# Router rows turned by transposing transfers, a step later, and one scale of the weight halves for each four experts

## Chip, cores and metric

The kernel runs on one core of one Trainium2 chip. Its time is the device time of one execution in microseconds (us); a comparison takes the median of several executions. Engines are named as in the profile: PE is TensorE's matmul, PEld its weight load, DVE VectorE, ACT ScalarE, POOL GpSimd, SP SyncE, which only issues transfers here.

## What is computed

Input `x` is 64 x 128 tokens of 256 values. A graph layer comes first: `x = x + norm_adj @ (layernorm(x) @ weight) + bias`, with a 128 x 128 adjacency normalised by its degrees. Then a mixture of eight experts: `x = x + ffn(layernorm(x))`, where

```python
logits = xt @ Wg + bg
top_vals, top_idx = top_k(logits, 2); top_probs = softmax(top_vals)
h = silu(xt @ w1) * (xt @ w3)      # for each expert, w1 and w3: 256 x 512
y = y + g[:, None] * (h @ w2)      # w2: 512 x 256, g the token's share of the expert
```

All is float32. The kernel computes the expert products only for the two experts that a token picks.

## The kernel before

**Groups and steps.** The 8192 tokens are 16 groups (NG) of 512, four tiles of 128 (G). A step n handles group n's graph layer: the first product with the adjacency `z` (L1271, PSUM banks 0 and 1), its copy by ScalarE (L658), the second product `gnn` (L1288, banks 2 and 3), the sum with x on VectorE (`residual`, L851), its statistics and the inverse deviation (`inverse`). The second layernorm of a group and the split of its rows into two float16 halves follow: ScalarE writes the high halves (`high_parts`, L685), GpSimd the low ones (`low_parts`, L520), both into `rows`, which has three buffers.

**Routing.** TensorE turns the 16 blocks of 128 x 128 of a group's two halves by 16 transposes (`turn_rows`, L1302) into two banks; ScalarE copies one bank (L666), VectorE the other (L870) into `rows_t`; TensorE multiplies with the halves of Wg (`router`, L1320). VectorE's `route` (L876 to L903) takes logits, the top two and a one-hot; TensorE counts the picks ahead of each token (`picks_before`, L1328 to L1334); VectorE's `places` (L909 to L916) gives each token its row in the region of its expert. GpSimd's `scatter` (L539) notes the token and sends each 128 rows to two places in `routed` in DRAM, by one indirect transfer each: eight for a group.

**Tiles.** A tile is 256 rows of one expert; there are 71, of which the last four are half tiles of 128 rows. SP loads a tile by one transposing transfer into `xt` (L423) and a small one with the rows' token and margin (L428), once TensorE is through with the products of the tile two before. TensorE then does 48 products (L1416, banks 0 to 3, four parts `hc`); ScalarE silu (L637) and the high half of the result (L627); VectorE the product of both (L1131) and the low half (L1117). The 24 down products (L1387) of the tile before come behind the 48. VectorE's `tile` begins with `read_meta` (L1097 to L1101). It ends with `take_target` (L1110), then `scale_y` of the tile before (L1150) and the gate (L1142). GpSimd's `add` (L562) adds a tile's two blocks of y to `out` by indirect accumulating transfers, each tile after the one before has landed. `take_target` of tile i has to wait until the adds of all tiles up to i-2 have landed:

```python
                    dve.wait_ge(y_added, adds_before(i - 1))
                nc.vector.tensor_copy(target[:, par, 0:parts(i)], staged[:, par, 0:parts(i)]).then_inc(target_ready, 1)
```

**Order of work.** Each engine's program is written out by hand in steps, and semaphores tie them. Steps 0 to 5 are the lead: graph layers and routing alone. Steps 6 to 15 do a graph layer and two tiles each (tiles 0 and 1 in step 6, up to 18 and 19 in step 15). A last step, 16, does tiles 20 and 21, then come tiles 22 to 70 alone. In a step with tiles, before the change, TensorE turns group n-1 between its two tiles (`finish`), VectorE routes it there and has its places inside the second tile, and GpSimd's order is: low parts of n-1, the add of the last tile of the step before, scatter of n-1, the add of the first tile. SP's order is: store of h1, load of x, load of two tiles.

**Tables.** Which expert and rows a tile has is worked out on VectorE from counts of picks: an early table in step 4 (after group 2 is counted), mid tables after steps 6 and 12, and a late one after step 16 with its second part (`located`, `half_tiles`) after tile 22.

**Weights.** The 24 weight matrices are cut into two float16 halves. All are scaled by one power of two, found from a bound on the norm: TensorE squares the weights of a pair of experts at the end of steps 0 to 3 (L1346), and in step 4 VectorE takes the diagonal (L1162), the largest value (L1169) and the scales (L947 to L964). Then ScalarE makes the high halves (L696), 1.1 us each, and VectorE the low ones (L971), 1.3 us each: experts 0 and 1 in step 4, up to 5 in step 5, 5 to 7 in step 6 on VectorE. The first tile waits for all of them.

Of the kernel before, what the change touches and what calls it, by code (L numbers as in the profile page):

```python
# [41 lines left out]
def build(nc, x, adj, gnn_w, gnn_b, wg, bg, w1, w3, w2, out):  # L42
# [34 lines left out]
    PAIRS = E // PAIR  # L77
    FREE = 2
# [20 lines left out]
    with ExitStack() as ctx:  # L99
# [40 lines left out]
        w_scale = sb("w_scale", [P, 1], F32)  # L140
        silu_scale = sb("silu_scale", [P, 1], F32)
        up_scale = sb("up_scale", [P, 1], F32)
        y_scale = sb("y_scale", [P, 1], F32)
# [39 lines left out]
        expert_tmp = sb("expert_tmp", [P, 2, E], F32)  # L183
        tile_row = sb("tile_row", [P, NTP], I32)
# [69 lines left out]
        rows_turned = sem("rows_turned")  # L254
        rows_taken = [sem(f"rows_taken{i}") for i in range(2)]
# [16 lines left out]
        scale_ready = sem("scale_ready")  # L272
        counts_ready = sem("counts_ready")
# [21 lines left out]
        def phase1_steps(step, between, recount):  # L295
# [4 lines left out]
            for n in range(LEAD + 1, NG):  # L300
                step(n, n % 2, "tiles")
                if n in COUNTED[1:]:
                    recount(COUNTED.index(n))
# [6 lines left out]
        def tiles_after(engine, tile, after={}):  # L310


            for i in range(INTERLEAVED, MID):
                tile(i, i % 2)
# [28 lines left out]
        def turn_bank(n, half):  # L343

            return bank[LEAD_TURN[half] if n < LEAD else half]
# [11 lines left out]
        assert MID - INTERLEAVED - 2 >= E  # L357

# [18 lines left out]
        def _(sp):  # L377
# [53 lines left out]

            def step(n, par, kind):
# [11 lines left out]
                if kind in ("tiles", "end"):  # L444
                    for k in range(PER_STEP):
# [33 lines left out]
        def _(pool):  # L479
# [118 lines left out]
            last_rows = {INTERLEAVED + t - 1: lambda t=t: scatter(NG - 1, (NG - 1) % 2, [t]) for t in range(1, G)}  # L598
# [5 lines left out]
        def _(act):  # L604
# [18 lines left out]
            def tile(i, par, between=lambda hc: None):  # L623
# [5 lines left out]
                if not is_first(i, 2):  # L629

                    act.wait_ge(down_ready, i - 1)
                for hc in range(HC):
                    act.wait_ge(up_ready, i * HC + hc + 1)
                    if not (is_first(i) and hc < 2):
# [3 lines left out]
                                         scale=silu_scale[:, 0:1]).then_inc(silu_ready, 1)  # L638
# [899 lines left out]
```

## Time and profile before

| | |
|---|---|
| median of 3 runs | 808.77 us (806.75 to 809.05) |
| profiled execution | 803.7 us |
| its span, first to last instruction | 801.9 us |
| busy | PE 718.7 us (90%), PEld 619.7, DVE 537.8 (67%), ACT 415.3 (52%), POOL 403.7 (50%) |
| mean granted TensorE clock | 0.961 of 2.4 GHz |
| products of tiles, L1416 and L1387 | 383.1 and 192.9 us |
| DMA engines' mean busy share | 0.51 |

The kernel is in three stretches: a lead until 128.8 us, the steps with tiles until 404.7 us, and the tiles alone. A busy share is an average over all three.

### The profile page before, as it was taken

To read this page: it belongs to the slowest core of one execution; us is meant where nothing else is said; L and a number is where in the kernel's file an instruction comes from. 1 tells how busy PE (TensorE), PEld (TensorE's weight loads), DVE (VectorE), ACT (ScalarE), POOL (GpSimd) and SP (SyncE) were. 2 spreads that over 40 slices of the span, in tenths; PEclk is the share of its full clock that TensorE was granted. 3 is DMA by queue.
4 is the path that set the end of the run, shared out by engine and by line. 5 is a ranking of instruction groups with operands and counts; after the bars stand their busy time and mean duration, and the time that the engine had idled before them with its cause. 6 is when DMAs were issued, how large, how long until landed. Compare 5 with 4: busy or idle time off the path is not lost.

```text
span 801.9 us, 22611 instructions
## 1 busy us (share of the span) xinstructions
PE 718.7 (90%) x6559; PEld 619.7 (77%) x6561; DVE 537.8 (67%) x1946; ACT 415.3 (52%) x1007; POOL 403.7 (50%) x419
## 2 busy tenths in 40 slices
PE   4986455999999999999999999999999999999972
PEld 3875334788887887888788888888888888888962
DVE  4678896778777877687886656556565655656542
ACT  3767793566675766677524434343443434444431
POOL 2267342766676667566665534343443434343332
PEclk9998767899999999999999999999999999999997
DMA  8983152365554656354465555453535445353431
GB/s 283 373 323 109 65 134 74 119 125 128 149 134 96 134 127 140 85 109 102 82 122 129 112 93 75 62 80 57 81 55 78 67 66 75 57 77 56 66 48 20
DMA packets 146562, 87.52 MB, mean 109 GB/s; under 512 B 97585, under 2 KB 138162, under 8 KB 146482
## 3 DMA queue, kind: packets, MB, share of 16 engines
q1 hardware_dynamic: 120306, 50.54, 26.5%
q0 software_dynamic: 26176, 35.94, 24.4%
q8 instruction: 47, 0.77, 0.4%
q14 instruction: 33, 0.27, 0.1%
HBM read 21.88 MB, written 46.47 MB: 85 GB/s over the span
## 4 chain that ended last, share of the span: by engine, by line
DMA 25%; issue 16%; PE 11%; DVE 10%; POOL 4%; ACT 1%; POOLq 1%; DVEq 0%; ACTq 0%
DMA out_dram<-y,target 25%; PE bank L1416 6%; DVE y L1150 5%; POOL out_dram L562 3%; PE bank L1387 3%; PE bank L1288 1%; POOL routed L548 1%; DVE shared L1117 1%; DVE shared L1131 1%; PE bank L1271 1%; PE bank L1320 0%; ACT rows_t L666 0%; DVE stats L832 0%; POOL rows L520 0%; DVE h L851 0%
## 5 line engine op out<-in xcount | busy, mean ns | idle before, releaser
L1416 PE MATMUL bank<-xt,weights 128*128 128x256 f16 (+1 forms) x3408 | 383.1, 271 | 11.1 <-DVE weights L971 9.9
L1416 PEld LDWEIGHTS bank<-xt,weights 128*128 x3408 | 327.5, 98 | 54.3 <-issue 13.1
L562 POOL DMA_INDIRECT out_dram<-y,target x138 | 215.9, 1565 | 270.6 <-DVE y L1150 233.1
L637 ACT ACTIVATE silu<-bank,silu_scale 128x256 f32<-128x256 f32 (+1 forms) x284 | 131.9, 465 | 172.3 <-PE bank L1416 127.7
L1387 PE MATMUL bank<-weights,shared 128*128 x1656 | 192.9, 273 | 4.8 <-DVE shared L1117 1.8
L1387 PEld LDWEIGHTS bank<-weights,shared 128*128 128x128 f16 x1656 | 160.3, 98 | 27.6 <-issue 8.5
L627 ACT CAST shared<-shared 128x256 f16<-128x256 f32 (+1 forms) x284 | 111.8, 394 | 114.9 <-DVE shared L1131 114.6
L548 POOL DMA_INDIRECT routed<-rows,slot_index x128 | 128.4, 1003 | 57.5 <-issue 56.9
L1131 DVE SCALAR_TENSOR_TENSOR shared<-bank,up_scale,silu 128x256 f32<-128x256 f32 (+1 forms) x284 | 129.6, 473 | 22.4 <-ACT silu L637 20.2
L1117 DVE TENSOR_TENSOR shared<-shared 128x256 f16<-128x256 f32 (+1 forms) x284 | 132.9, 468 | 15.7 <-ACT shared L627 3.4
L1110 DVE CAST target<-staged 128x2 uint32<-128x2 int32 (+1 forms) x71 | 12.0, 169 | 136.0 <-DMA out_dram<-y,target 135.9
L1288 PE MATMUL bank<-gw_sb,zt 128*128 128x256 f32 x256 | 77.5, 428 | 0.0
L520 POOL TENSOR_TENSOR rows<-xn,rows 128x256 f16<-128x256 f32 x64 | 47.2, 941 | 57.0 <-ACT rows L685 56.9
L1150 DVE TENSOR_SCALAR y<-bank,gate 128x256 f32<-128x256 f32 x138 | 60.5, 478 | 8.3 <-PE bank L1387 7.9
L1288 PEld LDWEIGHTS bank<-gw_sb,zt 128*128 128x128 f32 x256 | 46.2, 201 | 12.6 <-issue 1.6
L658 ACT COPY zt<-bank 128x256 f32<-128x256 f32 x64 | 23.4, 367 | 45.6 <-PE bank L1271 44.6
L1271 PE MATMUL bank<-adj_t,xn 128*128 128x128 f32 x256 | 40.4, 295 | 6.9 <-ACT xn L619 6.8
L1271 PEld LDWEIGHTS bank<-adj_t,xn 128*128 128x128 f32 x256 | 38.6, 209 | 9.7 <-ACT xn L619 3.7
L851 DVE TENSOR_TENSOR h<-bank,xg 128x256 f32<-128x256 f32 x56 | 22.9, 415 | 27.2 <-PE bank L1288 27.2
L676 ACT ACTIVATE xn<-h,shift,inv_std 128x256 f32<-128x256 f32 x64 | 35.5, 594 | 9.8 <-DVE shift L841 9.8
L1320 PE MATMUL bank<-wg,rows_t 128*128 128x8 f16 x384 | 13.3, 167 | 27.8 <-ACT rows_t L666 20.5
L1320 PEld LDWEIGHTS bank<-wg,rows_t 128*128 128x128 f16 x384 | 11.3, 97 | 31.2 <-ACT rows_t L666 23.4
(166 smaller groups left out, 542.9 us busy)
## 6 DMA issues: line engine op xcount, KB each, us to landing
weights<-in_L_ffn_W_dram SPq DMA_DIRECT2D x24, 512.0 KB, 9.4
out_dram<-h SPq DMA_DIRECT2D x16, 512.0 KB, 3.7
xg<-in_x_dram SPq DMA_DIRECT2D x14, 512.0 KB, 5.3
out_dram<-y,target POOLq DMA_INDIRECT x138
routed<-pad_rows SPq DMA_DIRECT2D x8, 264.0 KB, 3.1
routed<-rows,slot_index POOLq DMA_INDIRECT x128, 2.5
xt<-routed SPq DMA_TRANSPOSE x71
xr<-routed SPq DMA_DIRECT2D x67, 8.0 KB
```

The costliest lines, as they stand in the source:

```text
L520: nc.gpsimd.tensor_tensor(rows16[:, n % ROWS, t, D:2 * D], xn2[:, par, t, :], rows16[:, n % ROWS, t, 0:D], ALU.subtract).then_inc(low_read ...
L548: pool.indirect_dma_start(routed, bass.IndirectOffsetOnAxis(ap=slot_index[:, n % ROWS, k, t:t + 1], axis=0), rows[:, n % ROWS, t, :], None ...
L562: pool.indirect_dma_start(out, bass.IndirectOffsetOnAxis(ap=target[:, par, c:c + 1], axis=0), y[:, par, c, :], None, compute_op=ALU.add).t ...
L627: nc.scalar.copy(hh[:, par, 0, hc, 0:width(i)], hid[:, hc, 0:width(i)]).then_inc(hid_high, 1)
L637: nc.scalar.activation(silu[:, hc % 2, 0:width(i)], bank[hc][:, 0:width(i)], ACT.Silu, scale=silu_scale[:, 0:1]).then_inc(silu_ready, 1)
L1117: nc.vector.tensor_tensor(hh[:, par, 1, hc, s], hid[:, hc, s], hh[:, par, 0, hc, s], ALU.subtract).then_inc(hid_low, 1)
L1131: nc.vector.scalar_tensor_tensor(hid[:, hc, 0:width(i)], bank[hc][:, TILE:TILE + width(i)], up_scale[:, 0:1], silu[:, hc % 2, 0:width(i)], ...
L1150: scaled = nc.vector.tensor_scalar(y[:, par, c, :], y_bank(i, par, c), gate[:, par, c:c + 1], None, ALU.mult)
L1271: mm = nc.tensor.matmul(bank[t % 2][:, c * P:(c + 1) * P], xn[:, par, t, c * P:(c + 1) * P], adj_t[:, :], start=True, stop=True)
L1288: mm = nc.tensor.matmul(o, zt[:, t % 2, c * P:(c + 1) * P], gw_sb[:, c, :], start=False, stop=(c == KC - 1))
L1387: mm = nc.tensor.matmul(y_bank(i, par, c), hh[:, par, a, hc, c * P:(c + 1) * P], halves[:, bass.ds(w + ((4 + b) * PIECE + hc * D), D)], st ...
L1416: mm = nc.tensor.matmul(bank[hc][:, side * TILE:side * TILE + width(i)], halves[:, bass.ds(w + ((2 * side + a) * PIECE + k * HID + hc * P) ...
```

## The change

Two parts.

**Rows.** In the steps with tiles, TensorE's transposes and the two copies go. In their place SP issues, behind the h1 store and the x load and ahead of the two tile loads, four transposing transfers from `rows` in SBUF to `rows_t` in SBUF (`cross_rows`), once the group's low parts are there and the router before is through. The router, route, picks, places and the scatter of a group come a step later: router(n-2) between the first z products and the first gnn product of step n; route(n-2) on VectorE between the first two sums and the next statistics; places(n-2) ahead of the first tile. GpSimd's order becomes: scatter of tiles 0 and 1 of group n-2, low parts of n-1, scatter of tiles 2 and 3, the adds. The mid tables come a step later. Step 16 does groups 14 and 15; the last places stand in tile 22, the last scatters behind tiles 22 to 28.

**Scales.** Experts 0 to 3 have one scale and 4 to 7 another, found in steps 2 and 4. The cutting is spread: two experts in each of the steps 2 to 5. A table of three scales per tile (`scales_of_tiles`, seven VectorE operations in each `located`) is added, and a copy of a tile's three scales (`take_scale`), a tile ahead.

```diff
+            def cross_rows(n):
+                sp.wait_ge(low_ready, (n + 1) * G)
+                sp.wait_ge(logits_ready, 2 * n)
+                for t in range(G):
+                    sp.dma_start_transpose(rows_t[:, t // 2, t % 2, :, :, :].rearrange("p a c n -> p (a c) n"),
+                                           rows16[:, n % ROWS, t, 0:2 * D]).then_inc(rows_crossed, 16)
...
                 if kind in ("tiles", "end"):
+                    cross_rows(n - 1)
                     for k in range(PER_STEP):
                         i, tile_par = early(n, par, k)
                         load_tile(i + 2, tile_par)
...
                 if kind == "tiles":
+                    scatter(n - 2, par, [0, 1])
                     low_parts(n - 1, 1 - par)
-                    if is_first(n, LEAD + 2):
-                        scatter(n - 2, par)
-                    else:
+                    scatter(n - 2, par, [2, 3])
+                    if not is_first(n, LEAD + 2):
 
                         i, tile_par = early(n, par, 0)
                         add(i - 1, 1 - tile_par)
-                    scatter(n - 1, 1 - par, range(G) if n + 1 < NG else [0, 1])
                     add(*early(n, par, 0))
                     return
                 if kind == "end":
                     low_parts(n - 1, 1 - par)
                     add(*early(n - 1, 1 - par, 1))
-                    scatter(n - 2, par, [2, 3])
+                    scatter(n - 2, par, [0])
                     add(*early(n, par, 0))
-                    scatter(n - 1, 1 - par, [0])
                     add(*early(n, par, 1))
...
             def lead_step(n, par):
-                cutting = n == PAIRS
+                begun = scale_begun(n)
+                k = PAIR * (n - PAIRS_SHARING)
...
+            def take_scale(i, par):
+
+                nc.vector.tensor_copy(scale_now[:, par, :], tile_scale[:, bass.ds(i, 1), :].rearrange("p n k -> p (n k)")
+                                      ).then_inc(scale_taken, 1)
...
             def step(n, par, kind):
                 if kind == "end":
-                    tile(*early(n, par, 0), before_y=lambda: take_rows(n - 1))
-                    route(n - 1, 1 - par)
-                    tile(*early(n, par, 1), midway=lambda: places(n - 1, 1 - par))
+                    tile(*early(n, par, 0), before_y=lambda: route(n - 2, par))
+                    tile(*early(n, par, 1), midway=lambda: places(n - 2, par),
+                         before_y=lambda: route(n - 1, 1 - par))
                 elif kind == "tiles":
                     first_of_kind = is_first(n, LEAD + 2)
-                    if first_of_kind:
-                        low_weights(5)
                     residual(n, par, range(0, 2))
                     if not first_of_kind:
                         inverse(n - 1, 1, std2_ready, norm2_ready)
+                        route(n - 2, par)
                     if n + 1 < NG:
                         statistics1(n + 1, 1 - par)
                     if first_of_kind:
                         places(n - 2, par)
-                        low_weights(6)
                     residual(n, par, range(2, G))
-                    if first_of_kind:
-                        low_weights(7)
                     if n + 1 < NG:
                         inverse(n + 1, 0, std1_ready, norm1_ready)
-                    tile(*early(n, par, 0), before_y=lambda: take_rows(n - 1))
-                    route(n - 1, 1 - par)
+                    if not first_of_kind:
+                        places(n - 2, par)
+                    tile(*early(n, par, 0))
                     if n == NG - 1:
                         inverse(n, 1, std2_ready, norm2_ready)
-                    tile(*early(n, par, 1), midway=lambda: places(n - 1, 1 - par))
+                    tile(*early(n, par, 1))
...
                     def before_gnn(t):
                         if t == 0 and not is_first(n, LEAD + 2):
+                            finish(n - 2)
                             banks_free(a - 1)
...
                     gnn_products(n, par, before_gnn)
                     if is_first(n, LEAD + 2):
                         pe.wait_ge(tiles_ready, 1)
+                    else:
+                        picks_before(n - 2, par)
                     tile(a, a_par, w, (n + 1) * G)
-                    w = weights_of(b)
-
-                    pe.wait_ge(hid_ready, a * HC + 2)
-                    finish(n - 1, 1 - par)
-                    tile(b, b_par, w, midway=lambda: picks_before(n - 1, 1 - par))
+                    tile(b, b_par)
```

## Rows read from the trace of the kernel before

**Rows 1.** Windows of the lead (length; busy PE, PEld, DVE, ACT, POOL; PEclk, DMA share, GB/s)

```profile
37.46:51.16 13.70, 11.59 (x133) 9.90 (x130) 8.75 (x45) 9.06 (x21) 8.78 (x14) 1.00 1.08 383
51.16:64.61 13.45, 11.58 (x132) 9.90 (x129) 10.18 (x46) 9.05 (x21) 10.39 (x16) 1.00 0.63 224
67.52:70.96 3.44, 3.02 (x21) 2.23 (x20) 3.29 (x13) 0.46 (x2) 3.42 (x6) 1.00 0.22 79
37.46:128.76 91.30, 53.93 (x458) 43.43 (x456) 75.95 (x270) 62.85 (x109) 46.70 (x64) 0.79 0.51 161
```

**Rows 2.** Timeline of PE, tiles 0 and 1 to step 7 (start, length, instruction)

```profile
128.76 6.87 PE L1416 MATMUL bank<-xt,weights 128*128 128x256 f16 x48 [9.87 <-DVE weights L971]
...
138.78 4.34 PE L1416 MATMUL bank<-xt,weights 128*128 128x256 f16 x24
...
149.55 0.26 PE L1286 MATMUL bank<-bias,ones 3*128 3x256 bf16 x1
```

**Rows 3.** Timeline of PE, step 9 to the start of step 10, and step 15's

```profile
203.62 0.26 PE L1286 MATMUL bank<-bias,ones 3*128 3x256 bf16 x1
...
217.34 1.06 PE L1302 MATMUL bank<-ident,rows 128*128 128x128 f16 x16
219.06 0.76 PE L1320 MATMUL bank<-wg,rows_t 128*128 128x8 f16 x24 [0.66 <-ACT rows_t L666]
...
228.93 0.27 PE L1286 MATMUL bank<-bias,ones 3*128 3x256 bf16 x1
...
360.32 0.27 PE L1286 MATMUL bank<-bias,ones 3*128 3x256 bf16 x1
```

**Rows 4.** Windows: step 6's products, mid table, GNN part, route, places

```profile
111.00:115.00 4.00, 3.87 (x12) 2.82 (x13) 4.00 (x5) 3.78 (x6) 0.00 (x0) 0.54 0.10 34
149.52:154.18 4.66, 3.48 (x18) 2.74 (x18) 4.11 (x23) 2.58 (x5) 3.71 (x4) 1.00 0.24 87
203.80:212.21 8.41, 8.41 (x53) 6.74 (x53) 5.37 (x24) 6.04 (x13) 6.58 (x7) 1.00 0.36 126
219.96:222.39 2.43, 2.43 (x27) 2.18 (x26) 1.97 (x19) 0.96 (x2) 1.56 (x1) 1.00 0.03 7
224.09:225.00 0.91, 0.91 (x11) 0.75 (x8) 0.81 (x6) 0.91 (x4) 0.71 (x5) 1.00 0.43 26
```

**Rows 5.** Timeline of POOL: low parts, scatters and adds

```profile
86.45 2.56 POOL L520 TENSOR_TENSOR rows<-xn,rows 128x256 f16<-128x256 f32 x4 [2.10 <-ACT rows L685]
...
210.75 1.62 POOL L562 DMA_INDIRECT out_dram<-y,target  x1 [0.30 <-issue]
...
213.70 3.32 POOL L520 TENSOR_TENSOR rows<-xn,rows 128x256 f16<-128x256 f32 x4
...
225.83 1.06 POOL L548 DMA_INDIRECT routed<-rows,slot_index  x1 [0.70 <-issue]
...
236.15 1.61 POOL L562 DMA_INDIRECT out_dram<-y,target  x1 [0.30 <-issue]
...
740.49 1.55 POOL L562 DMA_INDIRECT out_dram<-y,target  x1 [4.58 <-DVE y L1150]
```

**Rows 6.** Timeline of DVE: targets, y, and the late table's first instruction

```profile
218.31 0.17 DVE L1110 CAST target<-staged 128x2 uint32<-128x2 int32 x1 [0.32 <-DMA out_dram<-y,target]
...
405.92 0.26 DVE L1048 COPY count<-bank 128x8 f32<-128x8 f32 x1
...
746.15 0.17 DVE L1110 CAST target<-staged 128x2 uint32<-128x2 int32 x1 [2.59 <-DMA out_dram<-y,target]
746.24 0.88 DVE L1150 TENSOR_SCALAR y<-bank,gate 128x256 f32<-128x256 f32 x2
```

**Rows 7.** Timeline of SP's queue: the load of a half tile

```profile
769.59 1.22 SPq L423 DMA_TRANSPOSE xt<-routed  x1
```

**Rows 8.** Window behind that load

```profile
771.50:772.00 0.50, 0.23 (x4) 0.08 (x2) 0.50 (x4) 0.50 (x3) 0.50 (x1) 1.00 0.18 34
```

**Rows 9.** Timeline of PE: tile 24's first products

```profile
421.16 4.10 PE L1416 MATMUL bank<-xt,weights 128*128 128x256 f16 x36 [0.53 <-DVE shared L1131]
```

More of the change, by code:

```diff
@@ L77, in build @@
     PAIRS = E // PAIR
+    SCALES = 2
+    SHARING = E // SCALES
+    PAIRS_SHARING = PAIRS // SCALES
     FREE = 2
@@ L308, in early, with tiles_after @@
             return (n - (LEAD + 1)) * PER_STEP + k, ((par - (LEAD + 1)) * PER_STEP + k) % 2
-        def tiles_after(engine, tile, after={}):
+        def tiles_after(engine, tile, after={}, first_tile=None):
             for i in range(INTERLEAVED, MID):
-                tile(i, i % 2)
+                if i == INTERLEAVED and first_tile is not None:
+                    first_tile(i, i % 2)
+                else:
+                    tile(i, i % 2)
                 if i in after:
@@ L597, in _ @@
             phase1_steps(step, lambda: stored(COUNTED[0]), lambda times: stored(COUNTED[times]))
-            last_rows = {INTERLEAVED + t - 1: lambda t=t: scatter(NG - 1, (NG - 1) % 2, [t]) for t in range(1, G)}
+            last_rows = {INTERLEAVED + t - 1: lambda t=t: scatter(NG - 2, (NG - 2) % 2, [t]) for t in range(1, G)}
+            last_rows.update({INTERLEAVED + G - 1 + t: lambda t=t: scatter(NG - 1, (NG - 1) % 2, [t])
+                              for t in range(G)})
             tiles_after(pool, add, {**last_rows, MID - 1: lambda: stored(NG)})
@@ L966, in low_weights @@
             def low_weights(k):
-                to, source = k * 2 * SLOT, (k + FREE) * SLOT
+                to, source, which = k * 2 * SLOT, (k + FREE) * SLOT, k // SHARING
                 for j in range(3):
@@ L1007, in located, with scales_of_tiles @@
                                         float(2 * SLOT), ALU.min, ALU.mult).then_inc(tiles_ready, 1)
+            def scales_of_tiles(c0, c1):
+                n = c1 - c0
+                table.mark(nc.vector.tensor_scalar(tile_tmp[:, 0, 0:n], tile_expert[:, c0:c1], float(SHARING), None,
+                                                   ALU.is_lt))
+                for j, of_half in enumerate((silu_scale, up_scale, y_scale)):
+                    table.link(nc.vector.tensor_scalar(tile_tmp[:, 1, 0:n], tile_expert[:, c0:c1], float(SHARING),
+                                                       of_half[:, 1:2], ALU.is_ge, ALU.mult))
+                    table.link(nc.vector.scalar_tensor_tensor(tile_scale[:, c0:c1, j], tile_tmp[:, 0, 0:n], of_half[:, 0:1],
+                                                              tile_tmp[:, 1, 0:n], ALU.mult, ALU.add))
             def half_tiles(c0, c1):
@@ L1141, in tile @@
                 dve.wait_ge(tanh_ready, i + 1)
-                nc.vector.tensor_scalar(gate[:, par, 0:parts(i)], tanh[:, par, 0:parts(i)], 1.0, y_scale[:, 0:1], ALU.add, ALU.mult
+                nc.vector.tensor_scalar(gate[:, par, 0:parts(i)], tanh[:, par, 0:parts(i)], 1.0, scale_now[:, par, 2:3], ALU.add, ALU.mult
                                         ).then_inc(gate_ready, 1)
@@ L1183, in lead_step @@
                     wg_largest()
-                if cutting:
-                    largest()
+                if begun is not None:
+                    largest(begun)
                 residual(n, par, range(0, 2))
-                if cutting:
-                    scales()
+                if begun is not None:
+                    scales(begun)
+                if n == PAIRS:
                     dve.wait_ge(counts_ready, 1)
@@ L1200, in lead_step @@
                     cut_router()
-                if cutting:
-                    low_weights(1)
+                if k >= 0:
+                    low_weights(k + 1)
             def last_lead_step(n, par):
@@ L1250, in _, with first_alone @@
             late_table()
-            tiles_after(dve, tile, {INTERLEAVED: lambda: located(MID, NT, coef, first[:, 0:1], half_tiles)})
+            def first_alone(i, par):
+                tile(i, par, midway=lambda: places(NG - 1, (NG - 1) % 2))
+            tiles_after(dve, tile, {INTERLEAVED: lambda: located(MID, NT, coef, first[:, 0:1], half_tiles)}, first_alone)
             scale_y(NT - 1, (NT - 1) % 2)
@@ L1307, in router @@
             def router(n, half):
-                pe.wait_ge(rows_taken[half], n + 1)
+                if n < LEAD:
+                    pe.wait_ge(rows_taken[half], n + 1)
+                elif half == 0:
+                    pe.wait_ge(rows_crossed, 16 * G * (n - LEAD + 1))
                 if half == 0:
@@ L1510, in _, with last_places @@
             phase1_steps(step, lambda: None, lambda times: counts(COUNTED[times], times + 1))
-            tiles_after(pe, tile, {MID - 1: lambda: pe.wait_ge(tiles_ready, len(ENDS) + 1)})
+            def last_places():
+                picks_before(NG - 1, (NG - 1) % 2)
+                counts(NG, len(ENDS) + 1)
+            tiles_after(pe, tile, {MID - 1: lambda: pe.wait_ge(tiles_ready, len(ENDS) + 1)},
+                        lambda i, par: tile(i, par, midway=last_places))
             down(NT - 1, (NT - 1) % 2)
```

154 lines of the change are left out of this document (77 added, 77 removed).

## The prediction

> **What bounds the kernel now.** I read the stages first, then each engine in order of time, then the waits behind the orders that the change touches. Three stretches matter.
>
> The lead, steps 2 to 5 and the products of step 6, takes 91.30 us in which VectorE is busy for 75.95 [rows 1]. In the two steps without weight cutting it is busy for only 8.75 of 13.70 and 10.18 of 13.45 us. The cutting comes late: TensorE stands still for 9.87 us ahead of the first expert tile, until VectorE's last cut [rows 2].
>
> In steps 7 to 15 TensorE is the bound. One step, from the first GNN product to the next, takes 228.93 - 203.62 = 25.31 us, and TensorE hardly stops in it. Turning the rows takes from 217.34 to the router at 219.06, 1.72 us, 0.66 of it a wait for ScalarE's copy [rows 3]. Over the nine step starts from 149.55 to 360.32, eight periods with two tables among them, the stretch is 210.77 us [rows 2, 3].
>
> From tile 22 on, TensorE does one tile in about 7.9 us, and nothing in the change touches that but the first of them.
>
> **The lead.** The halves' scales are found after two pairs of experts, so cutting starts in step 2. Its 24 + 24 instructions stay the same. The idle time of VectorE in steps 2 and 3, 4.95 + 3.27 = 8.2 us, takes some. What is added is a second set of norm and scales, at most the 3.3 us in which VectorE is busy in that stretch [rows 1], and seven small operations of the early table, about 0.2 us each as their neighbours in the table are (23 instructions in 4.66 us [rows 4]): 4.7 us. Since step 6's own GNN work on VectorE, some 2 us, no longer stands ahead of the first tile, I take 8.2 - 4.7 + 2 = 5 us earlier. Ends: 0, where chains between ScalarE and VectorE eat the filled idle time, and 9.9, all of the wait. ScalarE is covered: 62.85 busy in 91.30 us.
>
> **Step 6.** No turn, copies or router between tiles 0 and 1. Tile 0's products end at 128.76 + 6.87 - 0.17 = 135.46, tile 1's begin at 138.78: 3.3 us go [rows 2]. The router's 0.76 us move behind the next step's first z products, so step 7's GNN products come 0.65 later.
>
> **Steps 7 to 15.** TensorE's own work falls by 1.72 us a step to 23.6. But the moved steps close two new loops over VectorE, GpSimd and the transfers, and both are longer than 25.3.
>
> Call P the moment at which VectorE has the slots of group n-2 in step n. Behind it stand, in GpSimd's order, two tiles of scatters, the low parts of group n-1, two more tiles of scatters, and the add of the tile that ended the step before. The step's second tile can't take its target on VectorE until that add has landed (L1109, L1110), and behind this stand the scaling of y, the gate and the whole next step of VectorE. Its price:
> - 0.83 us from the slots to the first scatter (225.00 [rows 4] to 225.83), and eight scatters to the next add, 236.15 - 225.83 = 10.32 [rows 5];
> - four low parts: 2.56 us undisturbed, 3.32 among tiles [rows 5]; I take 2.9;
> - the add until it has landed: from 740.49 [rows 5] to the target at 746.15 [rows 6], 5.66 us; among other transfers 218.31 - 210.75 = 7.56. At the place in question only one tile load is near, so 5.7;
> - target, y, gate: 1.0 us (L1110 and L1150 [rows 6] and a small one);
> - VectorE's GNN part: 8.41 us from gate to tile today, with 5.37 busy, the rest being two waits for products that will be there by then, and gaps: 5.8. Then route, 2.43, and places, 0.91, which now both stand in it [rows 4].
>
> Sum: 0.83 + 10.32 + 2.9 + 5.7 + 1.0 + 5.8 + 2.43 + 0.91 = 29.9 us, 30.0 with the copies of scales. Today the same add stands ahead of the scatters, and route and places lie inside tiles, where VectorE has room.
>
> The second loop runs over the transposing transfers: P, 0.83, four scatters 5.16, low parts 2.9, the crossing, router 0.76, VectorE from the first product to the tile 212.21 [rows 4] - 203.62 = 8.59, route 2.43, places 0.91. The crossing is four transfers of 128 rows from SP's queue. The nearest rows are a half tile's load, also 128 rows of 512: it holds the queue for 1.22 us [rows 7], and the DMA engines are back at a 0.18 share in the half microsecond that ends 2.4 us after its start [rows 8]. So 3 x 1.3 + 2.1 = 6.0. Ends: 2.1, all beside each other, and 12, if a source in SBUF doubles it. Sum: 27.6 us. Being the shorter, it only makes TensorE wait: it is through with a step after 23.6 us, so some 4 us for the crossing and 2 in the products for VectorE. After a wait of that kind its clock falls: the products from 111.1 on ran at 0.54 for four us [rows 4]. That costs about 2 us of TensorE's time, and 6 are spare.
>
> SP's other work: tile loads come behind the crossing, at about P + 15 and P + 17, and TensorE wants them two products behind the gate, at P + 24. The h1 store and x load stand ahead of it, as today. Removed from ScalarE and VectorE (one copy each a step) is time that neither lacks, and the copy of three scales per tile, some 0.1 us, lies beside products.
>
> Eight periods of 30.0 make 240. The two mid tables, hidden in part today, stand in the loop whole: 4.66 + 1.5 us each [rows 4]. Step 15 lacks the next statistics, 2.1. From the first P to the last: 240 + 12.4 - 2.1 = 250.3.
>
> **The end.** P of step 7 is 8.59 + 2.43 + 0.91 = 11.9 behind its first product. After the last P: 20.7 until the gate, the next add 3.6, low parts 2.9, crossing 6.0, router 0.8, down products 2.6, half a tile 2.7, picks and counts 0.3, gate 0.2: 39.8. From there the table and tile 23 cost what they do today from 405.92 [rows 6] to 421.16 [rows 9], 15.2, plus places 0.8 and scales 1.5: 57.3. Before, from 149.55 to 421.16 is 271.6; after, 11.9 + 250.3 + 57.3 = 319.5, so +47.9.
>
> **Sum.** 47.9 + 0.65 - 5 - 3.3 = +40.2. The profiled execution took 803.7 us (its span is 801.9) and would take 844; it lies 5.1 below the median of the three runs, 808.8, against which I forecast 849.
>
> **A rule against the change.** Four transfers of a half tile's kind turn sixteen 128 x 128 blocks in 6.0 us by the rows, and TensorE turns as many in 1.06 [rows 3]. The Trainium skill, VectorE: DVE Perf Modes, section "The three transpose paths", gives TensorE 390 ns and the DMA crossbar 1309 ns for one such block, and the rules say to take TensorE if the output may go to PSUM. By its figure, one block after another, a crossing would be 21 us, the second loop 43 and the time near 965, an estimate. As a mechanism of this kernel, each microsecond of crossing beyond 8.3 is one more in each of eight periods and in the end step; a half tile of four blocks holds the queue for 1.22 us in all, which speaks against more than a few. I give such a crossing 1 in 100.
>
> **Rivals.** (1) The loops are shorter than TensorE's work: then the change brings what it removes, -5 - 3.3 - 9 x 1.72 - 3 in the end step, + 3 for scales in the tables: 785. For it: VectorE and GpSimd are far from full, and an order in which the add or the low parts overtake the scatters would do. It decides if the first loop comes under 25.3, which needs 4.7 us out of 30, nearly all of an add's landing. Against it: the orders are in the code. 0.12. (2) The target is never late and only the crossing's loop holds: 27.6 a step, 18 us less, 831. 0.10. (3) The crossing takes 12 us: the second loop is 33.6, 8 x 3.6 + 6 more, 884. 0.04. (4) The lead brings nothing: 854, within my range. (5) Gains and losses cancel near 809: 0.03.
>
> **How the numbers follow.** My forecast has 0.70. With 2.56 or 3.32 for the low parts, 5.66 or 7.56 for the add, and 0 or 9.9 for the lead, it runs from 838 to 867. The range 822 to 868 holds it and rival 2, and leaves out 1, 3, 5 and the page's rule, 0.20. A measurement of this kernel can tell 0.3% from nothing. Slower by more: 0.85. Within: 0.03. Faster: 0.12.
>
> **What would show it.** Steps 8 to 15 near 30 us; VectorE's L1110 of each second tile released by a DMA after some 9 us; TensorE idle ahead of each router; the low parts behind four scatters. First tile near 124 us. Step periods under 25 would make the forecast wrong, and a target that never waits would make its first loop wrong.

## The result and the profile after

The changed kernel takes 867.6 us (median of 4 runs, 864.7 to 871.8), the kernel before 808.4 beside it: a ratio of 1.074, 95% interval 1.068 to 1.080. It is slower, as forecast, but by 59 us and not by 40. The range ended at 868 against a median of 808.8, a ratio of 1.073; the measured ratio lies just above that end, and its interval holds the end. The execution that was profiled is the longest of the four: 871.8 us, its span 870.0, against a profiled 803.7 and 801.9 before. So between the two spans there are 68.1 us, of which some 9 are the choice of executions.

By stretch, in the traces: the first expert tile starts at 138.15 (before 128.76): +9.4. From there to step 7's first GNN product it takes 18.67 us (20.79): -2.1. From that product to tile 24 it takes 331.3 us (271.6): +59.7. After tile 24: +1.1.

**The steps.** The timeline of VectorE in step 10 of the changed kernel (start, length, instruction, idle time ahead and what ended it):

```profile
237.03 0.17 DVE L925 CAST slot_index<-slot_of 128x8 uint32<-128x8 f32 x1
...
250.02 0.42 DVE L1145 TENSOR_TENSOR shared<-shared 128x256 f16<-128x256 f32 x1 [0.28 <-ACT shared L650]
257.34 0.17 DVE L1138 CAST target<-staged 128x2 uint32<-128x2 int32 x1 [6.90 <-DMA out_dram<-y,target]
258.24 0.22 DVE L1175 TENSOR_SCALAR gate<-tanh,scale_now 128x2 f32<-128x2 f32 x1
258.37 0.42 DVE L869 TENSOR_TENSOR h<-bank,xg 128x256 f32<-128x256 f32 x1
259.86 0.42 DVE L869 TENSOR_TENSOR h<-bank,xg 128x256 f32<-128x256 f32 x1 [1.07 <-PE bank L1324]
...
268.40 0.17 DVE L925 CAST slot_index<-slot_of 128x8 uint32<-128x8 f32 x1 [0.22 <-DVE slot_of L923]
```

The same stretch on GpSimd:

```profile
238.04 1.06 POOL L571 DMA_INDIRECT routed<-rows,slot_index  x1 [4.59 <-issue]
...
242.97 2.72 POOL L543 TENSOR_TENSOR rows<-xn,rows 128x256 f16<-128x256 f32 x4
245.85 0.98 POOL L571 DMA_INDIRECT routed<-rows,slot_index  x1 [0.16 <-issue]
...
251.00 1.62 POOL L585 DMA_INDIRECT out_dram<-y,target  x1 [0.30 <-issue]
252.92 1.56 POOL L585 DMA_INDIRECT out_dram<-y,target  x1 [0.30 <-issue]
```

SP's queue:

```profile
245.72 6.01 SPq L451 DMA_TRANSPOSE rows_t<-rows  x4
252.66 1.45 SPq L437 DMA_TRANSPOSE xt<-routed  x1
```

and TensorE:

```profile
248.71 1.06 PE L1307 MATMUL bank<-adj_t,xn 128*128 128x128 f32 x8
253.54 0.78 PE L1359 MATMUL bank<-wg,rows_t 128*128 128x8 f16 x24 [3.77 <-DMA rows_t<-rows]
254.25 0.39 PE L1322 MATMUL bank<-bias,ones 3*128 3x256 bf16 x1
254.57 2.08 PE L1324 MATMUL bank<-gw_sb,zt 128*128 128x256 f32 x4
...
257.75 2.08 PE L1324 MATMUL bank<-gw_sb,zt 128*128 128x256 f32 x4
...
260.84 1.13 PE L1324 MATMUL bank<-gw_sb,zt 128*128 128x256 f32 x4
```

These are the links of the prediction's first loop: the slots at 237.03, scatters from 238.04, low parts, scatters, the add at 251.00, landed 6.3 us later. VectorE, which had nothing to do from 250.4 on, takes its target and then goes through the next step's residual, route and places to the slots at 268.40. The step is 31.4 us long; over steps 9 to 13 the average is 31.1.

The other fences show the second loop. The router stands 3.77 us, for the crossing, until 253.54, and the two products behind the gap take 2.08 us each, against 1.13: the granted clock was 0.50 from 254.25 to 259.83, and 1.00 from 260.84 on. From the slots to the router are 16.5 us, from the router to the next slots 14.9, which makes 31.4 as well. Which of the two holds the step is in the row at 259.86: VectorE has its target and its first sum done, and waits another 1.07 us for the second of those slow products. (In the next three steps it is 1.17, 1.15 and 0.74 us.) So in these steps the second loop holds, and the first would close some 1 us earlier. The two are nearly of one length.

**The lead.** Windows of steps 2 to 5, cut at the end of each router, and the stretch to the first tile (columns as in [rows 1]):

```profile
38.78:59.77 20.99, 15.20 (x133) 12.62 (x132) 16.54 (x55) 15.40 (x28) 12.57 (x17) 0.83 0.90 324
59.77:80.33 20.56, 14.81 (x133) 11.95 (x130) 15.42 (x52) 15.08 (x27) 12.87 (x16) 0.83 0.21 74
80.33:105.44 25.11, 12.06 (x85) 9.25 (x84) 21.54 (x86) 15.36 (x28) 12.79 (x18) 0.70 0.29 91
105.44:130.31 24.87, 12.27 (x85) 9.53 (x82) 14.66 (x51) 14.38 (x25) 13.10 (x16) 0.64 0.41 109
38.78:138.15 99.37, 62.17 (x457) 49.13 (x458) 74.35 (x272) 61.46 (x108) 52.02 (x68) 0.74 0.41 134
```

VectorE is busy for 74.35 us, where it was 75.95 [rows 1]: there is no more work, there is more waiting, 25 us in place of 15. Steps 2 and 3, whose idle time was to take the cutting, have got longer instead: 20.99 and 20.56 us against 13.70 and 13.45, with 4.5 and 5.1 us idle on VectorE where 5.0 and 3.3 had been. The largest wait is in step 5. The timelines of ScalarE, VectorE and TensorE there:

```profile
113.48 0.30 ACT L634 ACTIVATE std<-mean_var,eps 128x4 f32<-128x4 f32 x1 [1.00 <-DVE mean_var L845]
120.29 2.07 ACT L642 ACTIVATE xn<-xg,shift,inv_std 128x256 f32<-128x256 f32 x4 [6.51 <-DVE shift L859]
122.27 3.21 ACT L721 ACTIVATE weights<-weights,w_scale 128x1024 f16<-128x1024 f32 x3
125.39 1.90 ACT L690 COPY rows_t<-bank 128x1024 f16<-128x1024 f16 x2
127.18 0.30 ACT L634 ACTIVATE std<-mean_var,eps 128x4 f32<-128x4 f32 x1
```

```profile
116.33 3.64 DVE L982 SCALAR_TENSOR_TENSOR weights<-weights,w_scale 128x1024 f16<-128x1024 f32 x3
119.89 0.17 DVE L858 RECIPROCAL inv_std<-std 128x4 f32<-128x4 f32 x1
```

```profile
113.77 1.06 PE L1338 MATMUL bank<-ident,rows 128*128 128x128 f16 x16
126.43 0.48 PE L1359 MATMUL bank<-wg,rows_t 128*128 128x8 f16 x12 [11.61 <-ACT rows_t L690]
...
130.31 0.39 PE L1322 MATMUL bank<-bias,ones 3*128 3x256 bf16 x1 [0.57 <-ACT zt L682]
```

Group 4's rows are turned at 114.8. ScalarE copies them only at 125.39, behind a normalisation that waits for an inverse, which stands behind expert 6's low halves on VectorE (116.33 to 119.97). Step 6's products, at 111 us before, start at 130.31, and the first tile is right behind them.

**The end.** One wait was in no step of the forecast. TensorE and SP's queue in step 16:

```profile
446.84 7.83 PE L1457 MATMUL bank<-xt,weights 128*128 128x256 f16 x48 [6.04 <-DMA xt<-routed]
```

```profile
435.90 5.85 SPq L451 DMA_TRANSPOSE rows_t<-rows  x4
442.85 1.45 SPq L437 DMA_TRANSPOSE xt<-routed  x1
```

In steps 7 to 15 GNN products stand between a step's tiles, and a tile load behind the crossing is in time. In step 16 there are none, and the load comes 6 us late.

### The profile page after: what moved, and what is told of

It reads as the page before. It is cut to its first block, busy times and chain, and to the rows that moved or that the text cites. A ratio compares the mean times of both kernels' runs of the same rounds, so it can differ in the third digit from the quotient of the medians.

```text
span 870.0 us, 22433 instructions
## 1 busy us (share of the span) xinstructions
PE 742.6 (85%) x6383; PEld 632.5 (73%) x6387; DVE 543.6 (62%) x2044; ACT 403.4 (46%) x997; POOL 410.8 (47%) x419
## 4 chain that ended last, share of the span: by engine, by line
DMA 28%; issue 24%; DVE 15%; POOL 12%; PE 11%; ACT 5%; SPq 4%; POOLq 1%; DVEq 0%; ACTq 0%
DMA out_dram<-y,target 25%; PE bank L1324 6%; POOL routed L571 6%; DVE y L1183 4%; SPq L451 4%; POOL out_dram L585 3%; POOL rows L543 3%; DMA rows_t<-rows 2%; PE bank L1307 2%; ACT weights L721 2%; PE bank L1322 1%; ACT rows_t L690 1%; DVE stats L850 1%; DVE h L869 1%; ACT xn L700 1%
## 5 line engine op out<-in xcount | busy, mean ns | idle before, releaser
L1457 PE MATMUL bank<-xt,weights 128*128 128x256 f16 (+1 forms) x3408 | 384.4, 272 | 13.8 <-DMA xt<-routed 6.0
L1457 PEld LDWEIGHTS bank<-xt,weights 128*128 x3408 | 328.5, 99 | 58.3 <-issue 16.5
L661 ACT ACTIVATE silu<-bank,scale_now 128x256 f32<-128x256 f32 (+1 forms) x284 | 131.8, 464 | 161.8 <-PE bank L1457 159.9
L571 POOL DMA_INDIRECT routed<-rows,slot_index x128 | 134.0, 1047 | 102.5 <-issue 102.2
L1164 DVE SCALAR_TENSOR_TENSOR shared<-bank,scale_now,silu 128x256 f32<-128x256 f32 (+1 forms) x284 | 129.3, 472 | 42.8 <-ACT silu L661 39.5
L1138 DVE CAST target<-staged 128x2 uint32<-128x2 int32 (+1 forms) x71 | 16.9, 237 | 184.4 <-DMA out_dram<-y,target 184.3
L1145 DVE TENSOR_TENSOR shared<-shared 128x256 f16<-128x256 f32 (+1 forms) x284 | 121.9, 429 | 15.6 <-ACT shared L650 3.4
L1324 PE MATMUL bank<-gw_sb,zt 128*128 128x256 f32 x256 | 99.4, 526 | 0.0
L1324 PEld LDWEIGHTS bank<-gw_sb,zt 128*128 128x128 f32 x256 | 58.6, 253 | 18.3 <-issue 7.1
L543 POOL TENSOR_TENSOR rows<-xn,rows 128x256 f16<-128x256 f32 x64 | 43.9, 744 | 35.5 <-ACT rows L709 35.2
L1307 PEld LDWEIGHTS bank<-adj_t,xn 128*128 128x128 f32 x256 | 46.5, 245 | 15.5 <-ACT xn L642 7.1
L1307 PE MATMUL bank<-adj_t,xn 128*128 128x128 f32 x256 | 47.4, 330 | 9.9 <-ACT xn L642 9.4
```

Of the source, the lines that this page charges most:

```text
L543: nc.gpsimd.tensor_tensor(rows16[:, n % ROWS, t, D:2 * D], xn2[:, par, t, :], rows16[:, n % ROWS, t, 0:D], ALU.subtract).then_inc(low_read ...
L571: pool.indirect_dma_start(routed, bass.IndirectOffsetOnAxis(ap=slot_index[:, n % ROWS, k, t:t + 1], axis=0), rows[:, n % ROWS, t, :], None ...
L661: nc.scalar.activation(silu[:, hc % 2, 0:width(i)], bank[hc][:, 0:width(i)], ACT.Silu, scale=scale_now[:, par, 0:1]).then_inc(silu_ready, 1)
L1145: nc.vector.tensor_tensor(hh[:, par, 1, hc, s], hid[:, hc, s], hh[:, par, 0, hc, s], ALU.subtract).then_inc(hid_low, 1)
L1164: nc.vector.scalar_tensor_tensor(hid[:, hc, 0:width(i)], bank[hc][:, TILE:TILE + width(i)], scale_now[:, par, 1:2], silu[:, hc % 2, 0:widt ...
L1307: mm = nc.tensor.matmul(bank[t % 2][:, c * P:(c + 1) * P], xn[:, par, t, c * P:(c + 1) * P], adj_t[:, :], start=True, stop=True)
```

## The experiments

Times are medians, each beside runs of the kernel before on its chip (808.9, 808.0, 808.6, 807.6 and 808.0 us in the five groups); ratios are to those, with their 95% intervals in brackets. "Step" is the distance of two slots (`slot_index`) in the one trace of a run, for a step with tiles and without a table.

**One part alone.** scales_only and rows_only are the kernel before with one of the two parts of the diff.

> The kernel before, with the scales part of the change alone: two scales, two experts cut in each of steps 2 to 5, the table of scales, the copy of three scales a tile. Rows are turned on TensorE as before. My theory: the delay of the first tile (138.15 against 128.76, +9.4 us) comes from this part alone, from the order in which ScalarE and VectorE wait for each other in steps 2 to 5; so the first tile starts near 138 again, step 6 to 15 take what they took before (25.3 a step), and the time is 808 + 9 + 1 to 3 for the tables = 818 to 821. Rival, my forecast's step: the lead gets 5 us shorter, 803 to 806, and the first tile starts near 124. Rival: the lead's delay comes from the rows part (SP or GpSimd busy with other things); then the first tile starts near 129 to 131.

Measured: 817.8 us, ratio 1.013 (1.009 to 1.016). First tile 134.18, step 25.4.

> The kernel before, with the rows part alone: crossing by transposing transfers, router, route and places a step later, the scatters around the low parts. One scale, weights cut as before. My theory: the first tile starts at 128.8 as before, steps 8 to 15 take 31 to 31.5 us each, and the time is that of the whole change less the lead's 10 and the tables' 2: 854 to 859. Rival: the steps are long because of both parts (the copies of scales and longer tables), then the steps fall to under 30 and the time is below 850.

Measured: 857.4 us, ratio 1.063 (1.057 to 1.068). First tile 130.56, steps 30.4, 30.9 and 31.3.

The parts add up: 8.9 + 48.5 = 57.4 of 59. The rows make the steps long, the scales make the lead long. The first tile's 138.15 in the changed kernel's own trace is late even so: with the same lead it is at 134.2 to 135.4 here and in the runs below, so the scales delay it by some 4 to 6 us (130.56 and 128.76 without them), and 9.4 is one execution's figure.

**One loop shortened.** GpSimd's order in a step, `scatter(n - 2)` by tiles:

```
 changed:    [0,1] low [2,3] add(i-1) add(i)
 add_ahead:  [0,1] low add(i-1) [2,3] add(i)
 low_ahead:  [0] low [1,2,3] add(i-1) add(i)
```

> The whole change, with GpSimd's order in a step made: scatters of two tiles, low parts, the older add, scatters of the other two tiles, the newer add. It takes four scatters, 5.2 us, out of the first loop alone (slots, scatters, low parts, add, its landing, target). If only the first loop holds a step to 31.3 us, a step falls to about 27 to 28 and the time by 8 x 3.5 = 28 us, to 838 to 842. If the second loop (slots, two tiles' scatters, low parts, crossing, router, products, slots) is as long as measured in the trace, 16.4 us from the slots to the router and 14.9 from there to the next slots of which only some 1 us is a wait for the gate, a step falls by 0 to 1.5 us only: 856 to 867. I expect the second: 860.

Measured: 862.6 us, ratio 1.068 (1.063 to 1.073), steps 30.9 and 30.5.

> The whole change, with GpSimd's order: scatters of one tile, low parts, scatters of three tiles, the two adds. It takes two scatters, some 2.1 us net, out of the second loop alone; the first keeps its eight scatters and low parts. If the first loop holds the step, as my forecast said, nothing is gained: 866 to 869, VectorE's target still waits 6 to 7 us for the add in each step, and the router's wait shrinks. If the second holds it alone, a step falls by 2.1 us: 850.

Measured: 863.2 us, ratio 1.066 (1.063 to 1.069), steps 30.8 and 30.4.

VectorE's second target of a step in add_ahead, and then in low_ahead:

```profile
244.29 0.17 DVE L1137 CAST target<-staged 128x2 uint32<-128x2 int32 x1 [1.69 <-DMA out_dram<-y,target]
```

```profile
252.51 0.17 DVE L1137 CAST target<-staged 128x2 uint32<-128x2 int32 x1 [8.09 <-DMA out_dram<-y,target]
```

With the add ahead the target's wait shrinks from 6.9 to 1.7 us and the step stays, held by the router's wait (3.9 to 4.3 us in add_ahead's trace), behind which VectorE waits 3.0 to 4.0 us for the first product; with the low parts ahead the router's wait is gone and the target's grows to 8.1. Each loop shortened alone is worth 4 to 5 us by the medians, not much more than the runs of one kernel differ (864.7 to 871.8 for the changed one).

**Both shortened.**

```
 both_ahead, rows_both: [0] low add(i-1) [1,2] add(i) [3]
```

> The whole change, with GpSimd's order: scatters of one tile, low parts, older add, scatters of two tiles, newer add, scatters of the last tile. Each loop alone gained only 4 to 5 us in all; this shortens both. If the two loops of equal length are what holds a step to 31, the target of the second tile waits no more than 1 us, the router hardly waits, and a step is TensorE's work and VectorE's chain behind its products, 25 to 26.5 us; the time falls by 8 x 5 = 40 us or more, to 818 to 830. Rival: something shared holds the step (GpSimd's own issue time, contention among the transfers): then a step stays above 29 us and the time above 850.

Measured: 840.6 us, ratio 1.039 (1.035 to 1.043), steps 27.6 to 29.6. The direction is right (27 us, where each alone gave 5), the size isn't. The target still waits 1.8 to 3.0 us, and behind it VectorE in most steps waits another 0.6 to 2.7 us for the products behind the router, so the second loop still holds.

> The rows part alone (one scale, weights cut as before) with GpSimd's order of both_ahead. 857 less 40 = 812 to 822. If it comes under the 808.8 of the kernel before, crossing by transfers pays once no loop closes over it; if it stays at 815, removing 1.72 us of TensorE's turning a step doesn't pay for the chain that route and places now stand in.

Measured: 831.6 us, ratio 1.029 (1.026 to 1.032), 26 us below rows_only.

**The lead's order.** The moved lines alone:

```diff
 def lead_step (ScalarE)
+    take_rows(n - 1, 0); take_rows(n - 1, 1)
+    root(n, 1, ...)
     high_weights(k + 1)
-    root(n, 1, ...)
     normalise2(n, par)
-    take_rows(n - 1, 0); take_rows(n - 1, 1)
 def last_lead_step (ScalarE)
     root(n + 1, 0, ...)
+    take_rows(n - 1, 0); take_rows(n - 1, 1)
+    root(n, 1, ...)
     normalise1(n + 1, 1 - par)
     high_weights(E - 1)
-    take_rows(n - 1, 0); take_rows(n - 1, 1)
-    root(n, 1, ...)
 def last_lead_step (VectorE)
+    inverse(n + 1, 0, ...)
     low_weights(E - 2)
-    inverse(n + 1, 0, ...)
```

> The whole change, with the order of steps 1 to 5 mended on ScalarE and VectorE: the copies of the turned rows and the root ahead of the second expert's high halves and of the second normalisation, the inverse ahead of the last but one low halves. The same instructions. If the chains in program order cost the lead its time, as my theory says (rows turned at 114.8 us wait on ScalarE until 125.4), the first tile starts 7 to 12 us earlier, near 125, and the time is 854 to 860. Rival: the work itself fills the lead (VectorE's 74 busy us), then under 3 us are gained: 863 or more.

Measured: 860.8 us, ratio 1.066 (1.063 to 1.069), the first tile at 126.26, 8 us earlier than the 134 to 135 of its like. The median falls by 6.8 us. TensorE in step 5:

```profile
106.72 1.06 PE L1338 MATMUL bank<-ident,rows 128*128 128x128 f16 x16
108.44 0.46 PE L1359 MATMUL bank<-wg,rows_t 128*128 128x8 f16 x12 [0.66 <-ACT rows_t L690]
```

The wait of 11.61 us is 0.66.

> Both repairs together: GpSimd's order of both_ahead and the lead's order of lead_fixed. The gains add up if they are independent: 865 less 40 less 9 = 808 to 820. The rival of my forecast said that with orders in which add and low parts overtake the scatters the change would come to 785; I expect that not to be reached, since VectorE's chain behind the products (products, route, places) stays in the step, and its copies of scales and tables too.

Measured: 827.3 us, ratio 1.023 (1.016 to 1.029), 13 us below both_ahead, so neither 808 to 820 nor the rival's 785.

**The loops opened.** The main lines of target_ring (the buffer's index is left out):

```diff
-target = sb("target", [P, 2, 2], U32)
+target = sb("target", [P, 4, 2], U32)
 def take_target
-    dve.wait_ge(y_added, adds_before(i - 1))
+    dve.wait_ge(y_added, adds_before(i - 2))      # i < MID
```

> The whole change, with four buffers for the targets in place of two up to the middle of the tiles, so that a tile's target waits for the adds of three tiles before and no more for those of two before. This opens the first loop altogether, with GpSimd's order left as it is. If two loops of equal length hold the step, VectorE's waits for out_dram shrink from some 7 us a step to under 2, the router's wait for the crossing grows, and a step stays at 30 to 31: 858 to 865. If the first loop alone held it, a step falls to 27.6 or less and the time under 840.

Measured: 856.1 us, ratio 1.058 (1.053 to 1.064), steps 30.8. VectorE's waits for adds fall from 184 to 78 us in the whole kernel, and a step loses only some 0.2 us (31.1 to 30.8), since VectorE now waits for the product behind the router:

```profile
248.38 0.42 DVE L873 TENSOR_TENSOR h<-bank,xg 128x256 f32<-128x256 f32 x1 [5.08 <-PE bank L1329]
```

The whole kernel still gains 11.5 us, more than was expected. In the traces, most of it is in the two steps with a mid table: 36.0 and 36.7 us in the changed kernel, 31.0 and 30.6 here. There the table's 6 us stand behind the late target, and TensorE waits 5.32 us for VectorE in the first of them, so in those two steps the first loop did hold.

> all_fixed (827) with the four target buffers. There a step is 28.6 us: slots to router 15.0, router to the next slots 13.6; the target of the second tile waits 3.3 us, but behind it VectorE waits 1.4 us for a product in any case. If the second loop holds it now, the target's wait goes and at most 1 us a step is gained: 818 to 827. If the first still did, 8 x 3 = 24 us are gained: 803.

Measured: 821.2 us (812.8 to 827.5 in ten executions), ratio 1.011 (1.007 to 1.016), steps 26.7 to 29.9, 28.0 on average.

```diff
 VectorE, steps 8 to 15
     statistics1(n + 1, 1 - par)
+    places(n - 2, par)
     residual(n, par, range(2, G))
     inverse(n + 1, 0, ...)
-    places(n - 2, par)
```

> all_ring, with places ahead of the residual of the last two tiles on VectorE, 2.4 us earlier in the step. It takes 2.4 us out of the second loop and leaves all work: a step near 26.2 us, 15 to 19 us less than all_ring, 803 to 810. If not the second loop but something shared (GpSimd, the transfers) holds the step, nothing is gained.

Measured: 808.1 us, ratio 0.999 (0.997 to 1.001), steps 25.8 to 27.3, 26.6 on average. TensorE there:

```profile
249.34 1.06 PE L1309 MATMUL bank<-adj_t,xn 128*128 128x128 f32 x8
250.75 0.76 PE L1361 MATMUL bank<-wg,rows_t 128*128 128x8 f16 x24 [0.36 <-DMA rows_t<-rows]
251.44 0.28 PE L1324 MATMUL bank<-bias,ones 3*128 3x256 bf16 x1
251.65 1.13 PE L1326 MATMUL bank<-gw_sb,zt 128*128 128x256 f32 x4
```

The router waits 0.36 us and the products behind it take 1.13 us; the granted clock was 1.00 from 250.7 to 255.0.

> all_ring with two of the four crossing transfers left out: the rows of the third and fourth tile of each group from the sixth on don't reach the router, which takes there what the fifth group left. It prices the crossing inside the loop. Two transfers hold the queue 3.0 us less; if the second loop holds the step, it falls by 3 us, and the time by 20 to 24 us below all_ring's; if the crossing were hidden, by nothing.

This kernel leaves out two of the four transfers, so half of the tokens of each later group are routed by another group's rows and its output is wrong; it only serves to price the crossing. TensorE's tile products are as many as in all_ring (3408). Measured: 799.3 us, ratio 0.988 (0.983 to 0.992), steps 24.7 to 26.0, 25.3 on average: 22 us below all_ring's median. SP's queue in all_ring_half, then in all_ring:

```profile
238.21 2.50 SPq L455 DMA_TRANSPOSE rows_t<-rows  x2
```

```profile
243.75 5.85 SPq L455 DMA_TRANSPOSE rows_t<-rows  x4
```

3.35 us less of crossing are 2.6 us less of step (28.0 to 25.3), and the router no longer waits at all. The crossing stood in the loop at most of its price, until something else held the step.

**Whether either part pays.** before_lead is the kernel before with the first hunk of lead_fixed, scales_lead is scales_only with all of them; with "_ring" the four target buffers are added. rows_all_repairs is rows_both with before_lead's order, the ring and the earlier places.

> The kernel before with the scales part and lead_fixed's order of steps 1 to 5; rows turned on TensorE as before. In lead_fixed that order brought the first tile from 134.6 to 126.3 us. If it does here, the time is 818 less 8 = 808 to 812, and a first tile at 126 says that my 5 us were there and were lost to the order. If the first tile stays at 134, the gain of lead_fixed came from something in the rows part.

Measured: 809.8 us, ratio 1.003 (1.001 to 1.005), first tile 127.16.

> The kernel before with the copies of the turned rows and the root moved ahead of the high halves and of the second normalisation in steps 1 to 4, nothing else. There the first tile waits 9.87 us for VectorE's last low halves and not for the router, so the order should bring less: a first tile at 127 to 129, the time within 2 us of before, 806 to 809. If it brings 5 us or more, the order and not the scales is all that lead_fixed gained.

Measured: 803.8 us, ratio 0.997 (0.995 to 0.999), first tile 126.42.

> before_lead with four target buffers up to the middle of the tiles. In the kernel before, TensorE is the bound of a step (25.3 us) and VectorE's target waits beside it, so I expect no difference that can be told: within 2 us of before_lead. If the target's waits do reach TensorE there, 3 us or more are gained.

Measured: 802.8 us, ratio 0.994 (0.992 to 0.995).

> scales_lead with four target buffers. By the same argument within 2 us of scales_lead. If it comes to 803 or less, it is the best version.

Measured: 808.4 us, ratio 1.000 (0.998 to 1.002).

> The rows part alone (one scale, weights cut as before) with every repair: GpSimd's order of rows_both, four target buffers, places ahead of the last two residuals, the lead's order of before_lead. all_ring_places came to 808 with a step of 26.5 us; without tables and copies of scales I expect 803 to 808, so no gain over before_lead_ring (802.8), since a step of 26.5 is still 1.2 longer than the 25.3 of TensorE's own turning. Rival: at 798 or less the crossing pays once its loops are open.

Measured: 804.2 us, ratio 0.997 (0.994 to 0.999), steps 25.6 to 26.2.

With the same order mended, two scales cost 6 us more than one, and start the first tile no earlier. Where the 6 go is in the waits of TensorE in the trace of scales_lead for the two mid tables and for tile 24:

```profile
151.81 0.32 PE L1313 MATMUL bank<-bias,ones 3*128 3x256 bf16 x1 [3.20 <-DVE h L858]
...
312.17 0.26 PE L1313 MATMUL bank<-bias,ones 3*128 3x256 bf16 x1 [3.61 <-DVE h L858]
...
425.60 5.43 PE L1445 MATMUL bank<-xt,weights 128*128 128x256 f16 x48 [2.46 <-DVE shared L1162]
```

The same two waits in the kernel before:

```profile
154.75 0.26 PE L1286 MATMUL bank<-bias,ones 3*128 3x256 bf16 x1 [1.71 <-DVE h L851]
...
311.43 0.26 PE L1286 MATMUL bank<-bias,ones 3*128 3x256 bf16 x1 [1.91 <-DVE h L851]
```

With the 0.53 at tile 24 [rows 9], the waits in scales_lead are 5.1 us longer. The rows part, with all repairs, comes out with before_lead_ring, within what can be told. So the best version is the kernel before with an earlier copy and more target buffers, 0.65% under it, and neither part of the change is in it. The earlier copy alone gives 0.3%; what the buffers add is 1.0 us of medians, and the two intervals touch.

## Why the prediction was right in kind and wrong in size

- **What was right**: the sign; a step near its forecast length (31.1 us on average against 30.0); TensorE idle ahead of the router; VectorE's target released by an add; low parts behind four scatters. P below is, as there, the moment at which VectorE has a group's slots.
- **The first loop was sized well.** Its terms in step 10: slots to first scatter 0.84 (forecast 0.83), eight scatters 10.2 (10.32), low parts 2.72 (2.9), add to landed 6.3 (5.7), target to gate 1.0 (1.0), from there to the slots 10.2 (5.8 + 2.43 + 0.91 = 9.1). Of the last, 1.07 us are the wait for a product that the forecast had "there by then", and that wait belongs to the second loop. Without it the first loop is 30.3 us, against 29.9.
- **The second loop is the first step that failed.** It was put at 27.6, "the shorter", which "only makes TensorE wait". It is 31.4 us long and holds steps 10 to 13. Two terms were too small. The crossing takes 7.8 us from first issue to router and not 6.0: 1.5 us of queue for each transfer, where a half tile's load gave 1.22 [rows 7]. And from the first product behind the router to the slots it takes 14.3 us and not 11.9, because of the products at half clock, which I had called covered ("6 are spare"): spare time in TensorE's own work is none in a loop that runs through those products.
- **The rivals.** Rival 2 had the right loop (the crossing's) with the wrong length: target_ring opened the first loop and the steps stayed at 30.8, not 27.6, and the time at 856, not 831. Its condition, a target that is never late, did not hold. Rival 1 ("an order in which the add or the low parts overtake the scatters would do") is out: either gave 5 us, both gave 27. Rival 3's crossing of 12 us is out with the measured 7.8.
- **Steps 7 to 15.** From P of step 7 to P of step 15, 256.7 us against 250.3; almost all of the 6.4 are in the steps without a table, and the two with one took 72.7 against 72.4. Up to the first P 13.8 against 11.9; from the last P to tile 24, 60.8 against 57.3, in which the late tile load lies. Together 59.7 against 47.9.
- **The lead is the second step that failed, and the larger.** I put it at -5 us (its terms, 8.2 - 4.7 + 2, give 5.5), from VectorE's idle time in steps 2 and 3, with ends of 0 and -9.9 and no loss allowed. It is +4 to +6 (+9.4 in the profiled execution). The busy time was right (74.35 against 75.95, ScalarE 61.46 against 62.85), and it doesn't bound a stretch in which two engines wait for each other in program order. My end at 0, "where chains between ScalarE and VectorE eat the filled idle time", named the cause and gave it no price beyond the filling. The idle 8.2 us were no room for cutting either: lead_fixed and scales_lead have the same cutting, and start no earlier than before_lead with one scale.
- **Step 6**: -2.1 in the trace, -2.65 forecast. **Tables**: in scales_lead, with TensorE's turning, a mid table costs TensorE 1.5 to 1.7 us more, the size forecast for the scales, and tile 24 waits 1.9 us more, in place of 1.5.
- **The rule against the change.** Sixteen blocks crossed in 7.8 us, issue to use. The Trainium skill, VectorE: DVE Perf Modes, section "The three transpose paths", gives 1309 ns for one 128 x 128 block by the DMA crossbar; sixteen of them one after another would be 21 us, an estimate, and the trace does not bear that out for transfers that turn four blocks each. TensorE was still the better choice in the kernel as changed: the crossing is short, but it closes a loop.

Against the medians: 59.1 - 40.2 = 18.9 us too little. Some 9 to 11 of it are the lead; the rest are the longer steps and the end.

## What to carry to other kernels

When a step is put one iteration later, write down every cycle it closes (engine order, buffers, transfers), each with its length and with the slowed products behind its waits: two of nearly equal length hide each other, and shortening one shows next to nothing. A stretch in which engines wait for each other in program order can be far longer than the busy time of either, so a forecast for a change of its order needs a loss among its ends. And before work is moved off a bound engine, mend the order around it: here an earlier copy and two more target buffers gave what the whole change could not.

## What the hardware showed

- Four transposing transfers of 128 x 512 f16 from SBUF to SBUF held SP's queue for 5.68 to 6.06 us in the changed kernel, and two for 2.50 in all_ring_half. A load that turns 256 rows from DRAM held it for 1.25 to 1.45 us in the changed kernel, and one of 128 rows for 1.22 [rows 7]: in these rows the queue's time goes by the transfer more than by its rows.
- The accumulating transfers of one tile, two of them, had landed 5.7 us after the first issue among tiles alone (740.49 [rows 5] to 746.15 [rows 6]), 6.3 us behind eight scatters in the changed kernel, and 7.4 where scatters follow at once (247.63 to 255.06 in all_fixed).
- After the router's wait of 3.77 us TensorE's granted clock was 0.50 for 5.6 us, its lower level (1.2 GHz): GNN products took 2.08 us twice, then 1.13. After a wait of 0.36 us it was 1.00 and they took 1.13 at once. So the longer wait cost itself and some 2 us more, an estimate from the two products' 2 x 0.95.
